# The reciprocal products of the distance move to GpSimd

**Profile.** One profiled execution on the slowest core, in us unless ns is written; L12 is line 12 of the kernel. 1 busy time (PEld: TensorE's weight loads), 2 busy tenths in 40 slices (PEclk: granted clock), 3 DMA queues, 4 the chain that ended last, 5 costly groups with the idle time before them and its releaser, 6 DMA issues. The chain is left out here.

```text
span 1864.5 us, 20673 instructions
## 1 busy us (share of the span) xinstructions
PE 1231.6 (66%) x4268; PEld 525.7 (28%) x4268; DVE 1403.3 (75%) x2731; ACT 1274.0 (68%) x1175; POOL 593.7 (32%) x977
## 2 busy tenths in 40 slices
PE   2345665776667676776677665655513988969888
PEld 0111111322222222322232222222312444444534
DVE  5787877888888888888889867773476777868721
ACT  3379999989998999899998989888211323323221
POOL 4323323333333333343334211111155453525400
PEclk9998666667666766676667666776665998989989
DMA  1046646654556456644665455645100000000000
GB/s 34 6 92 137 137 93 133 124 110 93 111 120 131 96 103 122 131 100 98 122 131 105 91 119 118 124 91 106 60 0 1 1 0 12 1 11 0 0 12 12
DMA packets 32149, 143.78 MB, mean 77 GB/s; under 512 B 3808, under 2 KB 14304, under 8 KB 15712
## 3 DMA queue, kind: packets, MB, share of 16 engines
q0 software_dynamic: 18432, 134.23, 35.7%
q1 hardware_dynamic: 13664, 8.94, 1.6%
HBM read 6.84 MB, written 2.10 MB: 5 GB/s over the span
## 5 line engine op out<-in xcount | busy, mean ns | idle before, releaser
L1320 DVE SCALAR_TENSOR_TENSOR u<-scores,u 128x1024 f32<-128x1024 f32 x256 | 301.6, 1220 | 16.7 <-PE scores L403 4.0
L1305 DVE TENSOR_SCALAR u<-recip_q_bc,recip_k 128x512 f32<-128x512 f32 x512 | 241.2, 534 | 66.7 <-DMA v<-u 47.7
L768 ACT ACTIVATE w<-v 128x2048 f32<-128x2048 f32 x128 | 243.5, 1912 | 67.8 <-PE bc_pv L415 67.7
L415 PE MATMUL bc_pv<-w,v_group 128*9 128x512 f32 x1024 | 265.1, 674 | 13.9 <-ACT w L774 13.9
L774 ACT ACTIVATE w<-w,curvature_sb 128x2048 f32<-128x2048 f32 x128 | 245.9, 1992 | 0.4
L636 PE MATMUL scores<-u,qk_rows 128*128 128x512 f32 x512 | 222.7, 597 | 0.0
L403 PE MATMUL scores<-op_q,op_k 64*128 64x512 bf16 x512 | 191.7, 508 | 26.1 <-DVE u L1320 25.5
L1037 POOL DMA_DIRECT2D v<-u x128 | 114.6, 949 | 153.5 <-ACT u L742 113.2
L1329 DVE SCALAR_TENSOR_TENSOR v<-u 128x2048 f32<-128x2048 f32 x64 | 146.3, 2287 | 0.0
L636 PEld LDWEIGHTS scores<-u,qk_rows 128*128 128x128 f32 x512 | 98.6, 193 | 125.3 <-issue 124.4
L742 ACT ACTIVATE u<-u 128x2048 f32<-128x2048 f32 x64 | 122.4, 1912 | 2.0
(11 more groups left out here) (268 smaller groups left out, 2331.5 us busy)
## 6 DMA issues: line engine op xcount, KB each, us to landing
v<-u POOLq DMA_DIRECT2D x128, 1024.0 KB, 7.2
x_in<-in_x SPq DMA_DIRECT2D x32, 64.0 KB, 1.8
qk_rows<-in_h SPq DMA_DIRECT2D x2, 1024.0 KB
out_x<-x_res SPq DMA_DIRECT2D x8, 256.0 KB, 2.2
qk_rows<-in_w SPq DMA_DIRECT2D x3, 256.0 KB
w_qkvb_sb<-in_w_qkvb SPq DMA_DIRECT2D x1, 256.0 KB, 2.6
qk_rows<-in_pos_emb SPq DMA_DIRECT2D x16, 0.3 KB
w<-in_w_gate SPq DMA_DIRECT2D x1, 192.0 KB, 3.2
```

What stands on the lines that cost most here:

```text
L415: ins = nc.tensor.matmul(BCPV[32 * j:32 * j + HD + 1, :], VG[:, kt, j, :], W[:, j, kt * SEQ:(kt + 1) * SEQ], start=(kt == 0), stop=(kt == ...
L768: nc.scalar.activation(W[:, j, :], V[:, j, :], ACT.Ln, bias=0.0 if j in TWO_ROOTS else 1.0, scale=1.0 if j in TWO_ROOTS else 2.0).then_inc ...
L1305: ins = nc.vector.tensor_scalar(U[:, j, kt * SEQ:(kt + 1) * SEQ], RAS[:, j, :], RB[:, (b % 3) * QT + kt, ds(g * 4 + j, 1)], 1.0 / EPS, ALU ...
L1320: nc.vector.scalar_tensor_tensor(u, SC[half][:].rearrange("p a b -> p (a b)"), 0.0, u, ALU.max, ALU.mult).then_inc(S["u_done"], 1)
```

**Starting point.**

| what | value |
|---|---|
| time, median of 3 (range) | 1867.48 us (1867.15 to 1867.93) |
| the profiled execution, its span | 1866.26 us, 1864.5 us |
| busy share PE, DVE, ACT, POOL | 66%, 75%, 68%, 32% |
| L1305, r on VectorE, 128x512 | x512, 241.2 us in all, 534 ns each |
| L1320, u on VectorE, 128x1024 | x256, 301.6 us in all, 1220 ns each |
| L1037, issue of an addition on GpSimd | x128, 114.6 us in all, 949 ns each |
| between 300 and 1200 us: busy PE, DVE, ACT, POOL | 608.18, 762.25, 816.88, 275.81 us |

**Computes.**

```
dist2 = q_norm2 + k_norm2_t - 2 * (q @ k.T)
denom = max((1 - q_norm2) * (1 - k_norm2_t), 1e-8)
dist  = arccosh(max(1 + 2 * dist2 / denom, 1 + 1e-8)) / (sqrt_c + 1e-8)
out   = softmax(-dist / sqrt(8)) @ v
# then the output projection, residual, layernorm, a gated FFN, layernorm, and the second layer
```

**Modification.** GpSimd makes r: a new buffer RBG holds a group's 16 columns of 1/(1-k_norm2), copied once a group, and after its four additions of step i GpSimd does the 16 products of 512 columns of group i+1 into U. It waits for RAS and, with each head, for the addition that still reads that head of U. VectorE keeps only the multiplication of the scores. On GpSimd the copy of y1 into the residual (`keep_y1`) moves from between the additions to after the products; on VectorE `layernorm_attention` moves ahead of the first `head_u`.

```diff
--- before.py
+++ after.py
@@ -119,6 +119,7 @@
         V = sb("v", [P, GH, QT * SEQ])
         W = sb("w", [P, GH, QT * SEQ])
         L1T = sb("layer1_turns", [P, QT * SEQ])
+        RBG = sb("recip_k_group", [P, QT, GH])
         VG = sb("v_group", [P, QT, GH, HD + 1])
         OT = sb("o_t", [P, SEQ])
         O = sb("o", [P, 2, QT, NH, HD + 1])
@@ -226,7 +227,7 @@
 
         names = """w_loaded wscaled curv_root curv_chain rad_exp idf_ready idb_ready signs branch_known least_ready least_turned least_found least_spread guarded rows_spread
             x_loaded xt_ps xt_ev qkvb_ps qkvb_ev xres_ready ysq_ready m_ready n0_ready newton sn_ready th_ready
-            ball_chain yhat_ready yhsq_ready scal_ready vp_ready rb_ready split_chain qk_ready
+            ball_chain yhat_ready yhsq_ready scal_ready vp_ready rb_ready rbg_ready split_chain qk_ready
             qk_turned_ps recip_q_ps qk_turned_ev recip_q_ev score_ps r_done u_done v_done roots_done added_0 added_1 added_2 added_3 ln_done e_done pv_done first_root vg_ready ot_ev o_ps o_ev
             rz_done on_ready ont_ps ont_ev wo_ps ya_done bna_done mva_ready rsta rsta_ready y1_ready y1_copied y1t_ps y1t_ev
             up_ps up_ev gate_ps silu_done gate_tanh passed h_ready down_ps yb_done bnb_done mvb_ready rstb rstb_ready x1_ready stored setup_small
@@ -1036,6 +1037,19 @@
                 need(pool, "roots_done", 4 * n + j + 1, alone=True)
                 nc.gpsimd.dma_start(V[:, j, :], U[:, j, :], accum_op=ALU.add).then_inc(S[f"added_{j}"], 16)
 
+            def head_r(n, j):
+
+                if j == 0:
+                    need(pool, "rb_ready", tiles_by(n + 4), alone=True)
+                    nc.gpsimd.tensor_copy(RBG[:], RB[:, ds((n // QT) % 3 * QT, QT), ds((n % QT) * GH, GH)]).then_inc(S["rbg_ready"], 1)
+                    need(pool, "rbg_ready", n + 1, alone=True)
+                need(pool, "recip_q_ev", 4 * n + j + 1, alone=True)
+                need(pool, f"added_{j}", 16 * n, alone=True)
+                for kt in range(QT):
+                    ins = nc.gpsimd.tensor_scalar(U[:, j, kt * SEQ:(kt + 1) * SEQ], RAS[:, j, :],
+                                                  RBG[:, kt, j:j + 1], 1.0 / EPS, ALU.mult, ALU.min)
+                ins.then_inc(S["r_done"], 1)
+
             def gather_v(n):
 
                 g = n % QT
@@ -1092,6 +1106,8 @@
                     residual(k)
                     split_rows(k - 2, None, False)
                     split_scalars(k - 2)
+                for j in range(GH):
+                    head_r(0, j)
 
             def body(pool, i, has):
                 if has(0):
@@ -1104,9 +1120,10 @@
                     for j in range(GH):
                         if j > 0:
                             add(i, j)
-                        if j == 1 and has(-6):
-                            keep_y1(i - 6)
-                elif has(-6):
+                if has(1):
+                    for j in range(GH):
+                        head_r(i + 1, j)
+                if has(-6):
                     keep_y1(i - 6)
                 if has(-6):
                     hidden(i - 6)
@@ -1291,20 +1308,10 @@
 
             def keep_recip_q(n, j):
                 dve.wait_ge(S["recip_q_ps"], 4 * n + j + 1)
+                need(dve, "r_done", 4 * n - 4 + j + 1)
                 nc.vector.tensor_copy(RAS[:, j, :], BCPV[:]).then_inc(S["recip_q_ev"], 1)
 
             def head_u(n, j):
-
-                b, g = n // QT, n % QT
-                dve.wait_ge(S["recip_q_ev"], 4 * n + j + 1)
-                if j == 0:
-                    need(dve, "rb_ready", tiles_by(n + 4))
-
-                roots_added(dve, n - 1, j)
-                for kt in range(QT):
-                    ins = nc.vector.tensor_scalar(U[:, j, kt * SEQ:(kt + 1) * SEQ], RAS[:, j, :],
-                                                  RB[:, (b % 3) * QT + kt, ds(g * 4 + j, 1)], 1.0 / EPS, ALU.mult, ALU.min)
-                ins.then_inc(S["r_done"], 1)
                 with dve.If(general > 0):
 
                     dve.wait_ge(S["r_done"], 4 * n + j + 1)
@@ -1479,10 +1486,10 @@
                     project_to_ball(i + 6, i - 2 if has(-6) else None)
                 if has(-7):
                     layernorm_ffn(i - 7)
+                if has(-6):
+                    layernorm_attention(i - 6)
                 if has(1):
                     head_u(i + 1, 0)
-                if has(-6):
-                    layernorm_attention(i - 6)
                 if has(-6):
                     copy_y1_turned(i - 6)
                 if has(6):
```

**Effect.** The edit cost 27.3% of the run time.

The changed kernel takes 2376.9 us (median of 4, 2376.77 to 2377.4) against 1867.7 us before (4 runs), a ratio of 1.2727 with a 95% interval of 1.2705 to 1.2749. That is 509 us more, six times the 85 us that were forecast, and far above the range.

A forecast was written before the change was run, and what follows sets the result against it. ScalarE was taken to bound the kernel. A delay of about 3.1 us a group, 93 us over 30 groups, with some 10 us perhaps returned by the clock, led to a stated 1953 us, range 1905 to 2010.

The forecast's parts named there:

- What bounded the kernel before: ScalarE was taken to bound the kernel, busy 816.88 of 900 us, waiting nearly only for TensorE's weighing of the values.
- taking the products from VectorE would not help: The change takes 1.67 us of products a head, some 7 us a group, from VectorE, which isn't the limit.
- The ring through the first head: Last root, fourth addition, first r, u, y_t, weighing, logarithms: about 3.1 us later a group, 93 us over 30 groups.
- the sum: After roots end at 704.85: addition about 1.0, column copy 0.35, four products 2.6, u 2.36 us; y_t near 711.2.
- The length of a product: Estimated 0.65 us each on GpSimd, 2.6 us for four; at 1.0 us, 1.4 us a group more, 42 us in all.
- The other heads' r come every 2.6 us and are in time: On GpSimd, r for the heads after a group's first was to come every 2.6 us, in time.
- Some 10 us back from a higher granted clock: A less loaded TensorE with a higher granted clock may return some 10 us.
- The way to the other side: VectorE's shorter queue brings scores, gate and weighing forward, mostly removing ScalarE's 60.4 us wait: 1800 us; chance of faster 0.08.

**Why the forecast had the right direction and the wrong size.**

The forecast was 1953 us, 1905 to 2010; the kernel took 2376.9 us.

- **What bounded the kernel before, and that taking the products from VectorE would not help: right.** ScalarE was busy 817 of 900 us in the steady part. That relieving VectorE buys nothing shows best where nothing else got in the way: with VectorE making r for the first head of a group only, and GpSimd doing plain copies for the other three, VectorE was busy 642 of 900 us and the kernel took 1858.7 us; with all products on VectorE, in the same order of the queues, it was busy 764 us and the kernel took 1858.8 us.
- **The ring through the first head: right, and its size too, for a short operation.** The forecast was that the first r, now behind the last root and the fourth addition, delays u, the copy of y_t, the weighing and the logarithms by 3.1 us a group. With plain copies of 614 ns in place of the products the kernel took 1966.8 us and a group 3.5 us more. With the first head's r back on VectorE, and copies for the other three, it took 1858.7 us, and from the roots to the logarithms it was 12.7 us, where the copies had 16.5 and the kernel before 13.0. The first head's place is worth 108 us. (The terms of the sum add up to about 1950 us, not to the 1953 that was stated.)
- **The length of a product: the step that failed.** The sum put 0.65 us, after a GpSimd copy of the same shape (610 ns), and allowed 1.0 us at most. It takes 1.99 us. This is the main cause: by replacing the products with copies and changing nothing else, the time falls from 2376.9 to 1966.8 us, 410 of the 509 us lost. The size alone would not have given the time, though: with 2.0 us in place of 0.65 the forecast's own sum grows by 5.4 us a group, 162 us, to an estimate of some 2115 us. The rest is the next step. The trace of before already held a warning. GpSimd ran a tensor_scalar with two steps in the second layer, over inner rows of one or two elements, and it took 1352 ns at 256 columns, as its groups by shape in the kernel before show:

```profile
L1166 POOL TENSOR_SCALAR v_hat<-v 128x256 f32<-128x256 f32 x4 | 5.4, 1352 | 0.6 <-POOL w L1162 0.4
...
L1166 POOL TENSOR_SCALAR v_hat<-v 128x128 f32<-128x128 f32 x4 | 4.0, 1010 | 0.6 <-POOL w L1168 0.4
```

  By its slope, (1352 - 1010) / 128 = 2.7 ns a column, 512 columns give an estimate of 2.0 us. That this falls on the measured 1.99 us is in part luck, as those rows have another shape and another kind of scalar. A copy does no arithmetic and was the wrong row to price this from. With a minimum alone the operation took 1.56 us, with both steps but immediate scalars 1.92 us.
- **"The other heads' r come every 2.6 us and are in time": wrong as a consequence.** At 2.07 us from one start to the next, 16 products take 33.1 us of a period of 54.8 us, and GpSimd has some 17 us of other work and gaps in each group besides. GpSimd became the engine that sets the pace, and VectorE waited 795.1 us for r. A shorter operation bears this out: with the minimum alone in place of product and minimum (one run) GpSimd's time in these operations fell by 233 us and the kernel's by 245 us. There is also a return path that the sum did not have. The squares of y, late in GpSimd's queue, now come behind the products; VectorE and ScalarE turn them into y_hat, and GpSimd, which needs y_hat for its next square, waits for it (68.4 us in 16 waits between 300 and 1200 us). This wait is not new: before it was 100.1 us in 20 waits, some 4 to 5 us each in both. But then GpSimd had idle time to spare, and now the wait is part of the round that sets the pace. What it costs was not tried by itself.
- **Some 10 us back from a higher granted clock: wrong sign here.** TensorE was less busy, 452 instead of 608 of 900 us, and its mean granted clock there went from 0.67 down to 0.60. With plain copies in place of the products it was busy 539 us and the clock was 0.69; what that gave back was not measured.
- **The way to the other side**, that VectorE's shorter queue would bring the weighing forward and save ScalarE's waits, had no part. The two moves in the order of the queues alone, with the products left on VectorE, gave 1858.8 us, a ratio of 0.9958, and a shorter queue on VectorE added nothing to that (1858.7 us with copies on GpSimd for three of the four heads).

The Trainium skill, "GPSIMD Engine Reference", section "Engine selection", calls one-input work on GpSimd roughly line-rate. A copy here agrees (614 ns for 512 columns, 1.2 ns each); the tensor_scalar with a column and two steps does not (1995 ns, 3.9 ns each), and the measurement decides. The same skill's page "Perfetto Trace Analysis", section "GPSIMD Engine Instruction", advises timing GpSimd by the spacing of consecutive starts rather than by the reported spans. Here the two differ by 4%: 16 products in 33.11 us is 2.07 us each, and the reported mean is 1.995 us.

**What to carry to other kernels.**

Price an operation on a new engine from a row of that engine with the same kind of arithmetic, and not from a copy; on GpSimd the two differ by 1.4 us at 512 columns here. Idle time of an in-order engine is not free room: ask what the moved work stands behind and what stands behind it. With four products of 2 us a group on GpSimd, behind a late transfer, and the other twelve left on VectorE, the kernel took 2021.2 us against 1858.8 with all sixteen on VectorE: 162 us lost on an engine that was idle for nearly half the time. Copies of 0.6 us in such a place cost nothing.

**What the hardware showed that was not expected.**

The length of a GpSimd tensor_scalar over 128x512 float32 was nearly constant (1989 to 2056 ns over 512 of them), with VectorE busy or idle beside it. VectorE's multiplication into U took 1220 ns before and after. So no slowing of either by the other can be seen for this pair.

The mean granted clock fell although TensorE did less. The windows of the changed kernel (PE, PEld, DVE, ACT, POOL busy, then clock, DMA share, GB/s):

```profile
931.00:945.00 14.00, 0.48 (x1) 0.18 (x1) 2.44 (x3) 10.14 (x6) 13.06 (x11) 0.50 0.98 197
945.00:950.00 5.00, 4.43 (x15) 2.82 (x16) 4.72 (x16) 0.00 (x0) 4.85 (x3) 0.50 0.52 105
951.00:955.00 4.00, 4.00 (x17) 0.73 (x14) 2.81 (x3) 1.42 (x2) 3.84 (x3) 0.84 0.00 0
955.00:960.00 5.00, 4.82 (x24) 1.12 (x24) 0.58 (x1) 4.27 (x4) 4.76 (x4) 1.00 0.00 0
```

While TensorE waited for y_t, and in the busy stretch right after it, the clock stood at the lower level, 1.2 GHz; it was back at 2.4 GHz during the weighing. The weighing took 4.45 us where it took 4.25 before. The length of the wait does not settle the mean by itself, though: with copies in place of the products TensorE waited 174.4 of 900 us for y_t (before, 12.6 for y_t and 103.2 for y just ahead of it), and its mean clock was 0.69, also higher than before. What brought the mean down to 0.60 stays open.

One GpSimd group grew without a change of its own: the first of the subtractions of the splitting (L1014) takes 2.43 us in the groups shown, and the mean of that group of instructions is 1091 ns where it was 429. That is 2 us of GpSimd's time in such a group, 32 us over the kernel. With copies in place of all products the mean stayed at 429 ns; with the minimum alone it was 607 ns, and with four products a group 1125 ns. But the products are not needed for such a growth: with copies for three heads a neighbouring subtraction of 128x48 (L1036 there), 0.28 us in the other kernels, took 2.05 us as a median. The cause stays open.
